# A fused adaLN block on one core: score shifts placed ahead of row sums, an inverse transpose placed later, batch 0 reordered

## What was changed

The program of each engine is reordered; no arithmetic is added or removed, and tiles and transfers stay.

- Every batch from 1 to 6, DVE: `shift_scores` of slot m+1 comes ahead of `invert_sums` of slot m, for slots 1, 2 and 3.
- Every batch, PE and ACT: the transpose and copy of the first inverse (I0) come behind the projection and copy of the next batch's Q0; `RING` has Q0 and I0 exchanged. `scores` waits for the K copy in every batch.
- Batch 0: the maximum of the global scores (`global_hop`, `global_top`, `global_hop_back`, `global_shift`) and the second half of the statistics of batch 1 come ahead of the gate rows on DVE and ahead of the values on PE; the wait for the gates and the first transpose of probabilities come after the scores of slot 2; the first row sums come inside the batch.
- Last batch, PE: `global_mix` ahead of `window_out`.

```diff
-RING = (..., "X10", "X11", "K0", "I0", "Q0", "G", "F", "K1", "W1", "Q1")
+RING = (..., "X10", "X11", "K0", "Q0", "I0", "G", "F", "K1", "W1", "Q1")
...
 # PE, scores(b, m)
                 if m % 2 == 0:
-                    if isinstance(b, int) and b == 0:
-                        taken(f"K{c}", b)
+                    taken(f"K{c}", b)
                     taken(f"Q{c}", b)
...
 # PE, iteration(b, par)
                 project_v(b, 0)
                 if isinstance(b, int) and b == 0:
-                    global_hop(0)
+                    global_hop_back(0)
                 project_v(b, 1)
-                if isinstance(b, int) and b == 0:
-                    global_hop_back(0)
...
-                if isinstance(b, int) and b == 0:
-                    pe.wait_ge(gates_ready, 1)
-                turn_probs(b, 0)
+                if prev:
+                    turn_probs(b, 0)
                 turn_x(b + 1, 1 - par, 0, 0)
                 turn_x(b + 1, 1 - par, 0, 1)
-                global_turn(b)
+                if prev:
+                    global_turn(b)
                 scores(b, 2)
+                if isinstance(b, int) and b == 0:
+                    global_turn(0)
+                    pe.wait_ge(gates_ready, 1)
+                    turn_probs(0, 0)
...
                 project(b + 1, "K0", WK, 0)
-                turn_inverse(b, 0)
                 scores(b, 3)
                 project(b + 1, "Q0", WQ, 0)
+                turn_inverse(b, 0)
                 global_scores(b + 1, 1 - par)
...
 # PE, last_batch()
+                global_mix(last, last_par)
                 window_out(last - 1, 1 - last_par, 0)
-                global_mix(last, last_par)
...
 # PE, end of the setup
             gate_products()
+            global_hop(0)
             batches(pe, iteration)
...
 # ACT, iteration(b, par)
-                copy_turned(b, 0)
+                if prev:
+                    copy_turned(b, 0)
                 modulate(b + 1, 1 - par, 0, 0)
                 modulate(b + 1, 1 - par, 0, 1)
+                if not prev:
+                    copy_turned(b, 0)
...
                 take_keys(b + 1, 0)
-                take_inverse(b, 0)
                 exponentials(b, 2)
...
                 take_queries(b + 1, 0)
+                take_inverse(b, 0)
...
 # DVE, iteration(b, par)
-                global_shift(b)
                 if prev:
+                    global_shift(b)
                     shift_scores(b, 0)
                 normalise(b + 1, 1 - par, 1)
                 pick_modulation(b + 1, 1 - par)
                 pick_keys(b + 1, 1 - par)
                 if prev:
-                    invert_sums(b, 0)
-
                     shift_scores(b, 1)
+                invert_sums(b, 0)
+                if prev:
                     take_context(b - 1, 1 - par, 1)
                 take_turn(b, par)
                 if after:
...
                     gate_out(b - 1, 1 - par, 0)
+                shift_scores(b, 2)
                 invert_sums(b, 1)
-                shift_scores(b, 2)
                 take_mix(b)
+                shift_scores(b, 3)
                 if not after:
                     first_unit_statistics()
                 invert_sums(b, 2)
-                shift_scores(b, 3)
                 take_context(b, par, 0)
...
 # DVE, end of the setup
             shift_scores(0, 1)
+            global_top(0)
+            statistics(1, 1)
             dve.wait_ge(mod_rest_full, 1)
...
             nc.vector.scalar_tensor_tensor(gate_rows[:], gate_sign[:], 1.0, gate_rows[:], ALU.subtract,
                                            ALU.mult).then_inc(gates_ready, 1)
-            global_top(0)
-            statistics(1, 1)
-            invert_sums(0, 0)
+            global_shift(0)
```

More of the change, by code:

```diff
@@ L28 @@
 WARM_LOADS, WARM_ROWS = 14, 12
-DVE_BEFORE, DVE_FIRST, DVE_STEPS = 22, 9, 12
+DVE_BEFORE, DVE_FIRST, DVE_STEPS = 21, 10, 12
 F_FIRST, F_STEPS = 4, 6
@@ L37 @@
 X1_STORES = 5
-RING = ("V0", "V1", "I1", "X00", "X01", "W0", "X10", "X11", "K0", "I0", "Q0", "G", "F", "K1", "W1", "Q1")
+RING = ("V0", "V1", "I1", "X00", "X01", "W0", "X10", "X11", "K0", "Q0", "I0", "G", "F", "K1", "W1", "Q1")
 RING_FIRST = ("X00", "X01", "K0", "Q0", "K1", "Q1", "X10", "X11", "G")
```

## The computation

```python
sa, ca, ga, sb, cb, gb = (silu(c) @ wmod).reshape(8, 6, 1, 256) split on axis 1
ga, gb = sign(g) * max(|g|, 0.25)                  # for each of the two gates
h = layernorm(x) * (1 + ca) + sa
q, k, v = h @ Wq + bq, h @ Wk + bk, h @ Wv + bv    # 16 heads of 16
# token 0 attends to all 1024 keys; tokens 1.. : 8 windows of 64 tokens, one every 128,
# softmax(q k^T / 4) v inside each window; tokens outside the windows get 0
x = x + ga * (attention(h) @ Wo + bo)
h = layernorm(x) * (1 + cb) + sb
x = x + gb * (gelu(h @ bw1^T + b1) @ bw2^T + b2)   # bw = row mean of |w| times sign(w)
```

## Baseline

| | before |
|---|---|
| median of 3 runs | 536.75 us (536.6 to 540.14) |
| the profiled execution, its own time | 536.82 us |
| its span in the trace | 535.0 us |
| PE busy | 512.6 us, 96% |
| PE weight loads busy | 437.0 us, 82% |
| DVE busy | 434.6 us, 81% |
| ACT busy | 374.0 us, 70% |
| POOL busy | 292.3 us, 55% |
| PE busy, 120 to 240 us (four batches) | 114.6 of 120 us |
| mean granted TensorE clock | 0.994 |

### Its profile

The page is one execution under the profiler, slowest core; times in us unless marked ns, Lnnn a source line. Parts: engine busy times, 40 slices in busy tenths (PEclk is TensorE's granted clock), DMA queues, the critical chain, the costliest instruction groups (busy, mean ns, idle before and its releaser), DMA issues.

```text
span 535.0 us, 14207 instructions
## 1 busy us (share of the span) xinstructions
PE 512.6 (96%) x5156; PEld 437.0 (82%) x5156; DVE 434.6 (81%) x1052; ACT 374.0 (70%) x594; POOL 292.3 (55%) x270
## 2 busy tenths in 40 slices
PE   8998999998999999999999999999999999999997
PEld 7775877877787877868777899898999989999996
DVE  5887998988888988888887878887888888878762
ACT  2547786868688696878777677666767766676750
POOL 4116356271826436371648667655766765576643
PEclk8998999999999999999999999999999999999999
DMA  8727660815345180452521222212122212212112
GB/s 211 211 56 191 183 168 6 217 30 163 88 112 136 41 206 3 113 136 75 114 75 56 89 88 91 66 65 89 58 79 88 88 57 70 88 61 79 39 41 81
DMA packets 52209, 52.32 MB, mean 98 GB/s; under 512 B 3608, under 2 KB 51376, under 8 KB 52152
## 3 DMA queue, kind: packets, MB, share of 16 engines
q1 hardware_dynamic: 48808, 48.22, 32.1%
q10 hardware_dynamic: 3344, 3.31, 2.2%
HBM read 34.72 MB, written 16.79 MB: 96 GB/s over the span
## 4 chain that ended last, share of the span: by engine, by line
PE 61%; DVE 14%; issue 7%; ACT 5%; POOL 5%; DMA 4%; SPq 2%; ACTq 0%; POOLq 0%; DVEq 0%
PE bank L961 19%; PE bank L989 18%; PE bank L691 4%; PE bank L641 4%; DVE row_max L1343 3%; DVE row_sum L1358 3%; DVE prob L1349 3%; PE bank L940 2%; PE bank L655 2%; PE bank L581 2%; PE bank L583 2%; PE bank L582 2%; ACT v_diag L1110 2%; ACT prob L1134 2%; DMA x_pair<-in_x 2%
## 5 line engine op out<-in xcount | busy, mean ns | idle before, releaser
L989 PE MATMUL bank<-signs,act_hi 128*128 128x256 f32 x512 | 120.6, 278 | 0.7 <-DVE act_lo L1738 0.4
L1282 ACT ACTIVATE bank<-bank,ffn_small 128x512 f32<-128x512 f32 x128 | 95.4, 754 | 36.9 <-PE bank L961 36.9
L989 PE MATMUL bank<-signs,act_lo 128*128 128x256 f32 x512 | 120.2, 277 | 0.0
L1738 DVE TENSOR_TENSOR act_lo<-bank,act_hi 128x512 fp32r<-128x512 f32 x128 | 86.8, 689 | 26.2 <-ACT bank L1282 24.1
L989 PEld LDWEIGHTS bank<-signs,act_hi 128*128 128x128 f32 x512 | 96.3, 188 | 3.9 <-DVE act_lo L1738 1.3
L989 PEld LDWEIGHTS bank<-signs,act_lo 128*128 128x128 f32 x512 | 96.2, 188 | 2.5
L1280 ACT ACTIVATE act_hi<-bank,ffn_small 128x512 fp32r<-128x512 f32 x68 | 53.3, 784 | 34.1 <-PE bank L961 34.1
L2012 POOL TENSOR_TENSOR y<-y,y_tmp 128x256 f32<-128x256 f32 x64 | 47.4, 741 | 31.1 <-DVE y_tmp L1757 30.6
L1736 DVE CAST act_hi<-bank 128x512 fp32r<-128x512 f32 x60 | 41.0, 684 | 21.1 <-ACT bank L1282 21.1
L1358 DVE TENSOR_REDUCE row_sum<-prob 128x16 f32<-128x1024 f32 x32 | 38.9, 1214 | 18.6 <-ACT prob L1134 18.4
L961 PE MATMUL bank<-h_hi,signs 128*128 128x512 f32 x128 | 52.6, 411 | 0.0
(11 more groups left out here) (200 smaller groups left out, 1252.6 us busy)
## 6 DMA issues: line engine op xcount, KB each, us to landing
x_pair<-x_between SPq DMA_DIRECT2D x16, 512.0 KB, 3.9
out<-y SPq DMA_DIRECT2D x15, 512.0 KB, 2.9
x_pair<-in_x SPq DMA_DIRECT2D x24, 256.0 KB, 4.0
x_win<-in_x SPq DMA_DIRECT2D x16, 256.0 KB, 4.0
x_between<-x_win SPq DMA_DIRECT2D x16, 256.0 KB
x_rest<-in_x SPq DMA_DIRECT2D x8, 256.0 KB
x_between<-x_rest SPq DMA_DIRECT2D x8, 256.0 KB
f_gate_now<-gates_between SPq DMA_DIRECT2D x16, 128.0 KB, 3.8
```

The costliest lines, as they stand in the source:

```text
L989: done = nc.tensor.matmul(result[t % 2][:, 0:E], a[par][:, f, t * P:(t + 1) * P], w2_sign[:, f, :], start=f == 0 and a is act_hi, stop=f = ...
L1282: nc.scalar.activation(bank, bank, ACT.Gelu, scale=alpha1[:, f:f + 1], bias=bias1[:, f:f + 1]).then_inc(gelu_done, 1)
L1738: nc.vector.tensor_tensor(act_lo[par][:, f, :], bank, act_hi[par][:, f, :].bitcast(F32), ALU.subtract).then_inc(act_lo_ready, 1)
```

## Timing with the edit

The edit cost 0.69% of the run time.

The change made the kernel slower. Over 20 runs of each kernel the median is 542.47 us after and 539.43 us before, a ratio of 1.0069 with a 95% interval of 1.0052 to 1.0085. The ratio is that of the fast runs and not the quotient of the two medians, which is 1.0056. The prediction was 536.2 us, in a range that ended at 539.0 us. It started from 536.75 us, the median of three runs before, and forecast a change of -0.55 us; measured were +3.04 us between the medians of 20.

The account below looks back on a forecast made before the run. It took PE to bound the attention, busy 114.6 of 120 us over four batches. From 536.75 us, less 2 us in six batches, plus 1.5 us in batch 0, it predicted 536.2 us, range 532.8 to 539.0.

Parts of the forecast that it names:

- the prediction's term for batch 0: Batch 0: late gates delay the x load and the slot 2 shift, less the row sum; 1.5 us counted lost.
- the row sum: On DVE ahead of each shift: 1.21 us, with its reciprocal about 1.5 us, leaves the chain.
- late gates: Batch 0, DVE: maximum of 0.67 us and statistics of 1.38 us delay the gates by 2.7 us.
- The starting point: Time before the change, 536.75 us, from which the forecast was summed.
- The steady batches: Six batches: closed shift waits less the new Q0 wait, net gain about 0.35 us each, 2 us in all.
- those for DVE's shift: PE's waits of 0.55 us before slot 2 scores and 0.50 us before slot 3 scores; both can close.
- the output rows behind slot 2: Output projection, released by ACT just as slot 2's scores ended, so only 0.2 of 0.55 us counted as gain.
- ACT's copy of Q0: Global scores need Q0's bank and wait for this 0.69 us copy behind the projection: 0.3 to 0.4 us back.
- The way to a slower kernel: Full 0.69 us Q0 hold plus 0.1 us K wait cancel six batches' gain; batch 0 loses 2.7 us: 539.5 us.
- the wait for the K copy: Added K wait in the six batches, costing 0.1 us in the strongest slower case.

## Looking back

### Why the prediction was wrong

**The main cause of the measured outcome** is a transfer that lost its lead. The change puts about 2.5 us of DVE work, a maximum and the second half of the statistics of batch 1, ahead of the gate rows of batch 0. The sync queue loads x of batch 2 behind the store of these rows, so the load was issued at 42.08 us instead of 39.26. At 41.99 us ACT's queue starts the 1 MB load of a feed-forward weight, which before came 3.35 us behind the x load and now comes 0.09 us ahead of it. The 256 KB parts of x landed 7.9 us after their issue (median) instead of 4.0. DVE stood 8.02 us waiting for it, the shift of slot 2 stood behind DVE's statistics, and PE stood 7.26 us ahead of the scores of slot 3. With this weight load and the two behind it started later and all else as in the change, the parts landed in 3.9 us and the kernel took 1.0007 of the time before, against 1.0069 for the change. With the 2 us of statistics put back behind the gate rows, so that x is issued 2.66 us ahead of the weights again, it took 534.4 us, 0.9910 of the time before.

**The step that failed** is the prediction's term for batch 0. It let the gate rows, the load of x behind them and the shift behind that come 2.7 us late, and took off the row sum that leaves this chain: "plus 2.7, less the 1.5 us of row sum". That difference is 1.2 us; the prediction counted a loss of 1.5 us. The 2.7 us of late gates were right (the store of the gates came 2.8 us later, 39.82 against 37.01, of which 0.3 us had come about in the setup ahead of it), and so was the row sum (1.4 us with its reciprocal, of the 1.9 us by which the way from the statistics to the scores of slot 3 got shorter). The term moved the load in time and kept its length. The length grew by 4.2 us, from 4.91 to 9.08 us between the issue and DVE's first statistics on it. The trace of before showed the danger: the weight load started at 42.61 us on ACT's queue, 3.35 us behind the x load, so a delay of 2.7 us left it a lead of 0.65 us. That went as well, because the weight load itself started 0.62 us earlier after the change; no run shows why it did, nor what a lead of 0.65 us would have been worth.

Nor did the prediction have what the long wait did to the clock. PE stood idle from 48.6 us, the granted clock went from full to half by 52 us and came back at 62 us, more than 6 us after PE had gone back to work. With idle products filling the wait the clock stayed full, the stretch behind it took 5.03 instead of 7.47 us, and the kernel took 0.9995 of the time before. So 2.4 us of the loss are the half clock. Another 0.85 us had no term either: the transpose of the first inverse, moved by the change, now lies between the scores of slot 3 and the product with the values, which at full clock takes 5.03 us instead of 4.18. In all batch 0 lost 8.4 us up to the first product of batch 1's global maximum, where 1.5 us had been counted: 0.3 us in the setup, 2.5 of late gates, 4.2 of the longer load, 2.4 of the half clock and 0.85 of the new order, less the 1.9.

**The starting point** was off too. The forecast was added to 536.75 us, the median of three runs; over 20 runs the same kernel has a median of 539.43 us. So 2.7 of the 6.3 us between the time predicted and the time measured are the base, and 3.6 us are the change, forecast at -0.55 us and measured at +3.04. The change stayed within 1%, which the prediction held most likely, but on the side of slower.

**The steady batches** were forecast at 0.35 us a batch, 2 us in six. They gained 0.46 us a batch, 2.8 us between two landmarks that lie six batches apart, and the waits went as described: those for DVE's shift, 0.55 us ahead of the scores of slot 2 and 0.50 us ahead of those of slot 3, are gone; the output rows behind slot 2 now wait 0.42 us for ACT's h_full, so 0.13 of the 0.55 us arrives, where 0.2 was counted; and the global scores wait 0.34 us for ACT's copy of Q0, where 0.3 to 0.4 us was forecast. These waits come to 0.29 us a batch; the other 0.17 us of the gain was not taken apart, and no step of the prediction accounts for it. With these orders kept and the head of batch 0 as before, the kernel took 534.38 us, 0.9921 of the time before.

**The way to a slower kernel** that the prediction named, with ACT's copy of Q0 holding PE by its full 0.69 us in each batch, did not come about: that wait is 0.34 us, and the wait for the K copy that was added beside it does not show among PE's waits. The kernel became slower by another way.

On the transfers, the Trainium skill says in "DMA: Bandwidth & Descriptors", section "Issuing engines are not separate DMA queues", that transfers started by different engines run on the same DMA engines and interleave. The traces agree: the x load on the sync queue took 7.9 us with the weight load of ACT's queue in flight and 3.9 us without it.

On the clock, the Trainium skill's "TensorE: Matmul & The Clock Gate", section "What's actually happening", describes two levels, 1.2 and 2.4 GHz, set by how busy PE has been lately. The granted clock of 0.50 after PE's idle stretch, and of 1.00 where idle products filled it, agrees.

What stays open: the 0.70 us gained behind batch 7 was not taken apart. The ledger compares one execution of each kernel, 4.9 us apart, where the medians are 3.0 us apart; how much of it a typical run of the kernel before would share is not shown. The runs with the weight load later and with PE kept busy remove overlapping parts of the loss, so their gains are not to be added up.

### What to carry to other kernels

When a change delays the issue of a transfer, list what every other queue starts around the new time: a load of the same size took twice as long here (7.9 us instead of 4.0) once it had lost its lead over a big prefetch. Work that nothing waits for soon goes behind the instruction that releases a transfer, and a prefetch that is needed much later goes behind the loads that are needed now. A long wait of PE is priced with the work that follows it at the lower clock, not by its own length alone.

### What was not expected of the hardware

In the trace of the change a transfer in ACT's program starts long before the activation that stands ahead of it. The weight load stands behind the exponential of slot 1 in ACT's program; that exponential ran at 44.92 us, and the load was started at 41.99 us, 2.9 us earlier. So a place behind an activation on ACT did not by itself put it past that work. Moved behind the exponential of slot 2, which waited for DVE's shift until 51.72 us, it started at 51.73 us.
